# Eight of the last batch's gather one-hots made by the pool engine instead of VectorE

## The chip, the cores and the metric

The kernel runs on one core of one Trainium2 chip. The metric is the device time of one execution in microseconds (us). Besides the matrix engine (TensorE, "PE") the core has VectorE ("DVE"), ScalarE ("ACT"), the pool engine ("POOL") and queues that issue transfers (here mostly the sync queue, "SPq"). The engines run side by side, each its own list of instructions in order, and wait for each other on semaphores.

## The reference

Two layers of a small decoder over x of shape (4, 512, 128), with a context of 154 rows per batch element. Each layer adds a gated cross attention and a gated feed-forward part. Layer 0 is a usual attention of 16 heads and then a mixture of 9 small networks. Layer 1's attention is deformable: every query of every head reads five places ("taps") of the 154 key and value rows, and each place lies between two neighbouring rows:

```python
loc_x = jnp.mod(ref + off + loc, sign_lens[:, None, None, None])
xg = loc_x / (key_len - 1) * 2.0 - 1.0
ix = ((xg + 1.0) * key_len - 1.0) / 2.0
x0 = jnp.floor(ix)
sk = 0.5 * (w0 * _gather_pad0(Kh, i0) + w1 * _gather_pad0(Kh, i1))
sv = 0.5 * (w0 * _gather_pad0(Vh, i0) + w1 * _gather_pad0(Vh, i1))
scores = jnp.einsum('bhqd,bhqkd->bhqk', Qh / math.sqrt(HD), sk)
attn = jax.nn.softmax(scores, axis=-1)
ctx = jnp.einsum('bhqk,bhqkd->bhqd', attn, sv)
```

The change touches only how these rows are gathered, and only for the fourth (last) batch element.

## The kernel before, in words

The program is a list of pieces, written out by hand in the table `ORDER`. Every engine walks that same list and does its own part of each piece: `A...` is layer 0's attention, `F...` its feed-forward part, `G...` layer 1 (`G0` norm and positions, `G1` gathers, `G2a`, `G2b`, `G2c` softmax over taps and the weighted sum, `G3` the output and the last norm and product), `Z...` the last pieces of batch element 3, in halves. The number after the kind is the batch element, numbered from 0. The order of the pieces is thus the order of the work on every engine; waits are on counted semaphores.

**A gather** is a matrix product with a one-hot matrix. One unit `i` (80 in all: 4 batch elements times 4 quads of four heads times 5 taps; batch element 3 has units 60 to 79, the tap is `i % 5`, 0 to 4) goes through these steps:

- The sync queue loads the row numbers of the unit, the same for all 128 partitions, into one of four slots (`RINGS`) of the tile `OHM`/`JBM` (128 x 2048 16-bit numbers, 512 KB). It may do so once TensorE is through with the unit four before. For the rows beyond 128 one tile per quad, `OHR`/`JBR` (128 x 2560), is loaded in the same manner (`load_tails`).
- VectorE, in `onehot(i)`, compares the slot with the partition's own number, in place (line 1056: a tensor_scalar with is_equal), which makes the one-hot matrix and counts `oh_ready`. At tap 0 it does the same for the tail tile (line 1054). In piece `G1` of unit i it first calls `onehot(i + 1)`, then does its own product for unit i.
- TensorE waits for `oh_ready` and for the product of unit i-2 (`gk_used`), and gathers keys and values into half of the tile RING: 32 small products (line 951) and 8 for the tails (line 956).
- ScalarE copies the values away (`GV`, line 690) and counts `gv_ready`. VectorE, which waits for that, multiplies the keys with the query (`prod`, line 1376). After five taps it adds up (`dots`, line 1381).
- For batch element 3 the softmax and the weighted sum go quad by quad (`G2a`, `G2b`, `G2c` at lines 1389 to 1418), between the gathers. For the element before it, `G2c` (lines 1443, 1448, 1462) goes at once over all quads, and falls ahead of the last element's gathers.

The tail of the table is what matters here:

```
G1.2.19 G2a.2.0 G0d.3 G2b.2.0 G2c.2.0-2 G0e.3 G2c.2.3 G1.3.0-5 G2a.3.0 G1.3.6 G2b.3.0 G1.3.7 G2c.3.0 G1.3.8-10
G2a.3.1 G3a.2 G1.3.11 G2b.3.1 G2c.3.1 G1.3.12 G3b.2 G1.3.13-15 G2a.3.2 G1.3.16-18 G2b.3.2 G1.3.19 G2c.3.2 ...
```

POOL's program in this part is short: for each norm one small power (line 516, `rstd`), and at the start of the kernel and of batch elements 2 and 3 some memsets.

Of the kernel before, what the change touches and what calls it, by code (L numbers as in the profile page):

```python
# [8 lines left out]
ALU = mybir.AluOpType  # L9
# [3 lines left out]
B, S, D = 4, 512, 128  # L13
# [8 lines left out]
NK = 5  # L22
HN = H * NK
NQ = 4
UN = NQ * NK
RINGS = 4
# [17 lines left out]
C_ID, C_K0, C_KR, C_LOC, C_REF, C_RANK, C_TAIL, C_VALID, C_N = 0, 128, 129, 130, 134, 214, 222, 223, 224  # L44
# [42 lines left out]
def build(nc, x, ctxT, mask, maskT, kmask, gates, consts, wq, wk, wv, wo, bq_col, bk_col, rows,  # L87
# [9 lines left out]
    with ctx:  # L97
# [6 lines left out]
        def sem(name):  # L104
            return ctx.enter_context(nc.semaphore(name))
# [3 lines left out]
        cst = sb("cst", [128, C_N])  # L109
# [79 lines left out]
        OHM = OHA[:, 0:RINGS * NQ * S].rearrange("p (r j s) -> p r j s", r=RINGS, j=NQ)  # L189
# [148 lines left out]
        jb_in = [sem(f"jb_in{i}") for i in range(RINGS)]  # L338
        jbr_in = [sem(f"jbr_in{i}") for i in range(2)]
        oh_ready = sem("oh_ready")  # L340
        g_ready = sem("g_ready")
        gv_ready = sem("gv_ready")
        gk_used = sem("gk_used")
# [11 lines left out]
        def outputs_at(b, e):  # L355

            return b * (NE + 1) + e + (e >= FB)

        def down_count(k):

            return outputs_at(k // (NC * NE), k // NC % NE) + 1

        def of_quad(a, quad, n):

# [135 lines left out]
        @block.gpsimd  # L500
        def _(pool):
            done = [0]

            def step(ins):

                done[0] += 1
                ins.then_inc(pool_done, 1)
                pool.wait_ge(pool_done, done[0])

            pool.memset(GVf[:, 1024:1672], 0.0).then_inc(pre_pool, 1)  # L510
            step(pool.memset(mhalf[:], -0.5))

            def inverse_root(n):

                pool.wait_ge(var_ready, n + 1)
                pool.tensor_tensor(rstd[:], ve[:], mhalf[:], ALU.pow).then_inc(rstd_ready, 1)  # L516

            step(pool.memset(KA0[:], 1.0))
            pool.nop().then_inc(ka_clear, 1)
            inverse_root(0)  # L520
            pool.wait_ge(qs_ready, 1)
            for t, v in ((one_col, 1.0), (VH, 0.0), (VT, 0.0)):
                step(pool.memset(t[:], v))
            pool.nop().then_inc(pre_pool, 1)
            for t, v in ((r1[32:33, :], 1.0), (W9, 1.0)):
                step(pool.memset(t[:], v))
            step(pool.memset(pick[:], 0.0))
            for p in range(0, RR, 32):
                step(pool.memset(pick[p:p + 1, :], 1.0))
            step(pool.memset(pickT[:], 0.0))  # L530
            for p in range(0, RR, 32):
                step(pool.memset(pickT[p:p + 1, 0, 1:128], 1.0))
                for two in range(2):
                    step(pool.memset(pickT[p:p + 1, 1 + two].rearrange("p (j k) -> p j k", j=4)[:, :, 0:KT + 1 - two], 1.0))
            for n in range(B):
                step(pool.memset(TAB[:, n, 1].rearrange("p a h c -> p (a h c)"), 0.0))
            pool.nop().then_inc(pre_pool, 1)
            step(pool.memset(KA1, 1.0))
            step(pool.memset(OHf[:, n1 + NT * S2 + S:n1 + NT * S2 + 2 * S], 0.0))
            step(pool.memset(OHA[:].bitcast(F32)[:, 0:n0 // 2], 0.0))  # L540
            pool.nop().then_inc(pre_pool, 1)
            for piece in schedule:
                kind, b = piece[0], piece[1]
                if piece in norm_at and norm_at[piece]:
                    inverse_root(norm_at[piece])
                elif kind == "A0b" and b >= 2:

                    pool.wait_ge(st_ready, past[b])
                    pool.wait_ge(rstd_ready, sum(n in norm_at for n in schedule[:schedule.index(piece)]))
                    pool.memset(QAf[32:64], 0.0).then_inc(qa_clear, 1)  # L550
                    pool.wait_ge(qa_clear, b)
                elif kind == "Z1":
                    pool.wait_ge(var_ready, len(norms) + b + 1)
                    pool.tensor_tensor(rstd[:, halves[b]], ve[:, halves[b]], mhalf[:, halves[b]],
                                       ALU.pow).then_inc(rstd_ready, 1)
# [151 lines left out]
        def _(pe):  # L707
# [49 lines left out]
            for piece in schedule:  # L757
# [178 lines left out]
                elif kind == "G1":  # L936
# [4 lines left out]
                    if u == 0:  # L941

                        pe.wait_ge(p_ready, before(piece, "A3"))
                    pe.wait_ge(oh_ready, i + 1)
                    if i >= 2:
                        pe.wait_ge(gk_used, i - 1)
                    o = RING[:, i % 2, :].rearrange("p (t j c) -> p t j c", t=NT, j=NQ)
# [51 lines left out]
        def _(dve):  # L999
# [47 lines left out]
            def onehot(i):  # L1047

                b, u = divmod(i, UN)
                if u % NK == 0:  # L1050

                    k = i // NK
                    dve.wait_ge(jbr_in[k % 2], 64 * (k // 2 + 1))
                    dve.tensor_scalar(OHR[:, k % 2], JBR[:, k % 2], cst[:, C_KR:C_KR + 1], None, ALU.is_equal)
                dve.wait_ge(jb_in[i % RINGS], 16 * (i // RINGS + 1))
                dve.tensor_scalar(OHM[:, i % RINGS], JBM[:, i % RINGS], cst[:, C_K0:C_K0 + 1], None,  # L1056
                                  ALU.is_equal).then_inc(oh_ready, 1)
# [503 lines left out]
```

## Time and profile before

| | |
|---|---|
| median of three runs | 787.9 us (781.84 to 788.59) |
| the profiled execution, its own time | 787.12 us |
| its span, from the first to the last instruction | 785.3 us |
| busy: PE / DVE / ACT / POOL | 587.0 / 485.2 / 256.6 / 41.5 us |
| mean granted TensorE clock | 0.867 of full speed |
| line 1056, VectorE's one-hots | 80 instructions, 59.9 us, 748 ns each |

The span is what the trace covers; the execution's own time is 1.8 us longer. A group of instructions is named by its line, engine, operation and tile; "idle before" is how long the engine stood still just ahead of such instructions, and "<-" names what ended that wait. A busy share is an average over the kernel; what bounds a stretch is read from the chain of work that ended last.

### The profile page before, as it was taken

The numbers are of one execution on the slowest core, as the hardware profiler recorded it, in microseconds if no ns is written. First come the engines' busy times: TensorE is split into PE (matmuls) and PEld (weight loads), VectorE is DVE, ScalarE is ACT, GpSimd is POOL, SyncE is SP. The second block draws the span as 40 slices with busy tenths as digits, with TensorE's granted clock in tenths as the row PEclk, the third lists the DMA queues.
The fourth block names the chain that finished last, engine by engine and source line by source line (L and its number), as shares of the span: only waits on it lengthen the run. The fifth ranks groups of instructions, "written<-read, shape, count | busy, mean of one in ns | idle before, by whom it ended". The sixth has DMA issues, their size and how long they took to land.

```text
span 785.3 us, 14664 instructions
## 1 busy us (share of the span) xinstructions
PE 587.0 (75%) x6028; PEld 416.3 (53%) x6038; DVE 485.2 (62%) x1173; ACT 256.6 (33%) x431; POOL 41.5 (5%) x52
## 2 busy tenths in 40 slices
PE   2354675889987889898969898989498996506724
PEld 1222223566744463687745672778177896406623
DVE  5584662656503754667978551677755377598983
ACT  0001161522372265333515345324164331201101
POOL 2700000020000000002000000000000000000001
PEclk9775596989999999999989999999589999657765
DMA  3491000044000002893400005780000785068600
GB/s 96 98 290 53 13 2 0 27 55 73 6 1 0 1 6 69 237 282 104 73 1 1 14 7 183 215 260 26 0 15 5 227 258 193 5 188 261 206 22 28
DMA packets 40234, 70.72 MB, mean 90 GB/s; under 512 B 9739, under 2 KB 26492, under 8 KB 39964
## 3 DMA queue, kind: packets, MB, share of 16 engines
q1 hardware_dynamic: 30676, 63.64, 29.4%
q10 hardware_dynamic: 9492, 6.14, 2.7%
q8 instruction: 48, 0.79, 0.4%
q14 instruction: 18, 0.15, 0.1%
HBM read 65.82 MB, written 3.95 MB: 89 GB/s over the span
## 4 chain that ended last, share of the span: by engine, by line
PE 49%; DVE 29%; DMA 8%; ACT 7%; issue 4%; POOL 2%; SPq 1%; POOLq 0%; ACTq 0%; DVEq 0%
PE DOWN L752 11%; PE UP L915 9%; PE RING L951 5%; DMA OHA<-scratch_positions 4%; DVE nmax L1242 3%; PE RING L956 3%; DVE xn L1027 2%; DVE OHA L1056 2%; PE RING L823 2%; PE MISC L717 2%; PE MISC L726 2%; PE SUM L738 2%; PE SUM L739 2%; DVE GV L1448 2%; DVE dots L1381 2%
## 5 line engine op out<-in xcount | busy, mean ns | idle before, releaser
L752 PEld LDWEIGHTS DOWN<-W,hT 128*128 128x128 f32 x1152 | 151.5, 194 | 24.1 <-ACT hT L663 3.4
L752 PE MATMUL DOWN<-W,hT 128*128 128x128 f32 x1152 | 153.7, 278 | 2.9 <-DVE acc L1072 2.2
L663 ACT ACTIVATE hT<-UP,b 128x512 f32<-128x512 f32 x144 | 97.9, 687 | 123.9 <-PE UP L915 123.5
L915 PE MATMUL UP<-xnTf,W 128*128 128x512 f16 x432 | 121.6, 395 | 2.3 <-ACT hT L663 1.7
L951 PE MATMUL RING<-TAB,OHA 128*128 128x32 f16 x2560 | 78.1, 179 | 39.4 <-DVE OHA L1056 21.3
L951 PEld LDWEIGHTS RING<-TAB,OHA 128*128 128x128 f16 x2560 | 74.0, 98 | 48.8 <-DVE OHA L1056 27.7
L690 ACT ACTIVATE GV<-RING 128x256 f32<-128x256 f32 x80 | 30.7, 384 | 135.6 <-PE RING L956 120.0
L1056 DVE TENSOR_SCALAR OHA<-OHA,cst 128x2048 f16<-128x2048 bf16 x80 | 59.9, 748 | 15.6 <-DMA OHA<-scratch_positions 14.0
L1242 DVE TENSOR_REDUCE nmax<-RING 128x3 f32<-128x462 f32 (+1 forms) x96 | 53.5, 584 | 22.8 <-PE RING L826 19.1
L915 PEld LDWEIGHTS UP<-xnTf,W 128*128 128x128 f16 x432 | 41.3, 101 | 32.2 <-issue 6.1
L956 PE MATMUL RING<-TAB,OHA 128*128 128x128 f16 x640 | 54.6, 235 | 0.0
L1072 DVE SCALAR_TENSOR_TENSOR acc<-DOWN,W,acc 128x128 f32<-128x128 f32 x128 | 35.9, 343 | 30.1 <-PE DOWN L752 29.7
L516 POOL TENSOR_TENSOR rstd<-ve,mhalf 128x4 f32<-128x4 f32 x15 | 15.1, 1008 | 716.0 <-DVE ve L1024 716.0
L717 PE MATMUL MISC<-cst,xn 128*128 128x128 f32 x60 | 13.7, 370 | 49.8 <-DVE xn L1027 49.7
L1376 DVE TENSOR_TENSOR prod<-RING,Qx 128x256 f32<-128x256 f32 x60 | 25.3, 422 | 39.3 <-ACT GV L690 38.5
L627 ACT ACTIVATE PT<-RING 128x512 f32<-128x512 f32 x54 | 30.9, 598 | 43.5 <-PE RING L849 29.4
L823 PE MATMUL RING<-mb,identb 128*128 128x462 bf16 (+1 forms) x72 | 27.7, 384 | 20.2 <-DVE nmax L1242 11.0
L956 PEld LDWEIGHTS RING<-TAB,OHA 128*128 128x128 f16 x640 | 41.4, 105 | 0.0
L717 PEld LDWEIGHTS MISC<-cst,xn 128*128 128x128 f32 x60 | 9.2, 186 | 53.0 <-DVE xn L1027 40.9
L1027 DVE TENSOR_SCALAR xn<-X,mv,rstd 128x128 f32<-128x128 f32 x60 | 23.0, 557 | 17.0 <-POOL rstd L516 17.0
L1270 DVE RECIPROCAL rden<-MISC 128x16 f32<-128x16 f32 x16 | 4.1, 257 | 43.8 <-PE MISC L865 43.8
L826 PE MATMUL RING<-KA,QAf 128*128 128x154 bf16 x192 | 27.5, 250 | 0.0
(321 smaller groups left out, 802.3 us busy)
## 6 DMA issues: line engine op xcount, KB each, us to landing
OHA<-scratch_positions SPq DMA_DIRECT2D x80, 512.0 KB, 5.3
OHA<-scratch_tail_positions SPq DMA_DIRECT2D x48, 160.0 KB, 4.7
OHA<-scratch_positions SPq DMA_DIRECT2D x16, 160.0 KB, 4.1
hT<-in_w ACTq DMA_DIRECT2D x3, 768.0 KB, 6.4
W<-in_w ACTq DMA_DIRECT2D x3, 768.0 KB
scratch_q_parts<-qs SPq DMA_DIRECT2D x4, 384.0 KB, 2.5
QAf<-scratch_q_parts SPq DMA_DIRECT2D x3, 384.0 KB
X<-in_x ACTq DMA_DIRECT2D x4, 256.0 KB, 5.4
```

Source lines behind the costliest of these rows:

```text
L627: act.activation(PTs[i % PS], RING[:, i % 2, :], ACT.Exp).then_inc(p_ready, 1)
L663: act.activation(hT[:, i % HS, :], UP[:, i % 2, :], ACT.Silu, bias=b1[:, e, c:c + 1], scale=1.0 / W1SCALE).then_inc(h_ready, 1)
L717: last = pe.transpose(MISC[0:width, t * 128:(t + 1) * 128], src[:, t, :], ident)
L752: last = pe.matmul(DOWN[:, n % 2, t * 128:(t + 1) * 128], hT[:, (k + c) % HS, t * 128:(t + 1) * 128], W2[:, e, c, :], start=(c == 0), stop ...
L823: pe.matmul(o, identb[:], mb[:, t, :].unsqueeze(1).broadcast_to((128, n, S2)), start=True, stop=False)
L915: last = pe.matmul(UP[:, i % 2, :], W1[:, pw, e, c * 128:(c + 1) * 128], xnTf[:, b % 2, px], start=(n == 0), stop=(n == 2))
L951: pe.matmul(o[:, t, j, :], OHM[:, i % RINGS, j, t * 128:(t + 1) * 128], TAB[:, b, 0, part, quad * NQ + j, :], start=((j, t, part) == (0, 0 ...
L956: last = pe.matmul(o[:, t], OHR[:, (b * NQ + quad) % 2, n, t * 128:(t + 1) * 128], TAB[:, b, 1, part, quad * NQ:(quad + 1) * NQ, :], start ...
L1027: last = dve.tensor_scalar(xn[:, t, :], X[:, b, t, :], mv[:, t, 0:1], rstd[:, t:t + 1], ALU.subtract, ALU.mult)
L1056: dve.tensor_scalar(OHM[:, i % RINGS], JBM[:, i % RINGS], cst[:, C_K0:C_K0 + 1], None, ALU.is_equal).then_inc(oh_ready, 1)
L1072: last = dve.scalar_tensor_tensor(out=acc[:, t, :], in0=o, scalar=W9[:, b % 2, t, e:e + 1], in1=acc[:, t, :], op0=ALU.mult, op1=ALU.add)
L1242: dve.tensor_reduce(nmax[:, h:h + n, t], RING[:, i % 2, 0:n * S2].rearrange("p (h k) -> p h k", h=n), AX.X, ALU.max, negate=True).then_inc ...
```

## The change

Of the last batch element's 20 units, the eight with tap 1 or 3 (units 61, 63, 66, 68, 71, 73, 76, 78: the second and fourth tap of each quad of heads) get their one-hot from POOL. The same comparison, on the same tile, in place, stands in POOL's program at piece `G1` of the unit two before, with a wait for that unit's load alone. VectorE's `onehot` returns ahead of its wait and its comparison for these units. TensorE waits for the new semaphore `oh_pooled` there, and its counts of `oh_ready` for the others are lowered by the number of pooled units before. The loads, their order and their conditions are the same.

```diff
@@ -338,6 +338,7 @@
         jb_in = [sem(f"jb_in{i}") for i in range(RINGS)]
         jbr_in = [sem(f"jbr_in{i}") for i in range(2)]
         oh_ready = sem("oh_ready")
+        oh_pooled = sem("oh_pooled")
         g_ready = sem("g_ready")
         gv_ready = sem("gv_ready")
         gk_used = sem("gk_used")
@@ -359,6 +360,8 @@
         def down_count(k):
 
             return outputs_at(k // (NC * NE), k // NC % NE) + 1
+
+        pooled = [i for i in range((B - 1) * UN, B * UN) if i % NK in (1, 3)]
 
         def of_quad(a, quad, n):
 
@@ -549,6 +552,11 @@
                     pool.wait_ge(rstd_ready, sum(n in norm_at for n in schedule[:schedule.index(piece)]))
                     pool.memset(QAf[32:64], 0.0).then_inc(qa_clear, 1)
                     pool.wait_ge(qa_clear, b)
+                elif kind == "G1" and b * UN + piece[2] + 2 in pooled:
+                    i = b * UN + piece[2] + 2
+                    pool.wait_ge(jb_in[i % RINGS], 16 * (i // RINGS + 1))
+                    pool.tensor_scalar(OHM[:, i % RINGS], JBM[:, i % RINGS], cst[:, C_K0:C_K0 + 1], None,
+                                       ALU.is_equal).then_inc(oh_pooled, 1)
                 elif kind == "Z1":
                     pool.wait_ge(var_ready, len(norms) + b + 1)
                     pool.tensor_tensor(rstd[:, halves[b]], ve[:, halves[b]], mhalf[:, halves[b]],
@@ -941,7 +949,10 @@
                     if u == 0:
 
                         pe.wait_ge(p_ready, before(piece, "A3"))
-                    pe.wait_ge(oh_ready, i + 1)
+                    if i in pooled:
+                        pe.wait_ge(oh_pooled, pooled.index(i) + 1)
+                    else:
+                        pe.wait_ge(oh_ready, i + 1 - sum(p < i for p in pooled))
                     if i >= 2:
                         pe.wait_ge(gk_used, i - 1)
                     o = RING[:, i % 2, :].rearrange("p (t j c) -> p t j c", t=NT, j=NQ)
@@ -1052,6 +1063,8 @@
                     k = i // NK
                     dve.wait_ge(jbr_in[k % 2], 64 * (k // 2 + 1))
                     dve.tensor_scalar(OHR[:, k % 2], JBR[:, k % 2], cst[:, C_KR:C_KR + 1], None, ALU.is_equal)
+                if i in pooled:
+                    return
                 dve.wait_ge(jb_in[i % RINGS], 16 * (i // RINGS + 1))
                 dve.tensor_scalar(OHM[:, i % RINGS], JBM[:, i % RINGS], cst[:, C_K0:C_K0 + 1], None,
                                   ALU.is_equal).then_inc(oh_ready, 1)
```

POOL, at the end of its program (`rstd` is the power of a norm, `OHA` the tile that holds all one-hot slots, `jb_in` with a number the load into that slot). Before:

```order
L550 MEMSET QAf 32x4096 [waits rstd_ready,st_ready]
L516 TENSOR_TENSOR rstd<-ve,mhalf 128x4 [waits var_ready,qa_clear]
L516 TENSOR_TENSOR rstd<-ve,mhalf 128x4 [waits var_ready] x7
L554 TENSOR_TENSOR rstd<-ve,mhalf 128x2 [waits var_ready] x2
L97 UNCONDITIONAL_BRANCH
```

Now:

```order
L519 TENSOR_TENSOR rstd<-ve,mhalf 128x4 [waits var_ready] x6
L558 TENSOR_SCALAR OHA<-OHA,cst 128x2048 [waits jb_in1]
L558 TENSOR_SCALAR OHA<-OHA,cst 128x2048 [waits jb_in3]
L558 TENSOR_SCALAR OHA<-OHA,cst 128x2048 [waits jb_in2]
L558 TENSOR_SCALAR OHA<-OHA,cst 128x2048 [waits jb_in0]
L558 TENSOR_SCALAR OHA<-OHA,cst 128x2048 [waits jb_in3]
L558 TENSOR_SCALAR OHA<-OHA,cst 128x2048 [waits jb_in1]
L558 TENSOR_SCALAR OHA<-OHA,cst 128x2048 [waits jb_in0]
L558 TENSOR_SCALAR OHA<-OHA,cst 128x2048 [waits jb_in2]
L519 TENSOR_TENSOR rstd<-ve,mhalf 128x4 [waits var_ready]
L562 TENSOR_TENSOR rstd<-ve,mhalf 128x2 [waits var_ready] x2
```

Eight comparisons stand ahead of the last three powers (that of piece G3c of batch element 2 and those of the two halves), each behind nothing but its load.

VectorE, at the first gathers of batch element 3 (line 1443, 1448 and 1462 are the weighted sum of the element before; 1054 the tail one-hot; 1056 the one-hot; 1376 `prod`). Before:

```order
L1443 TENSOR_TENSOR GV<-GV,pos 128x1024 [waits dve_done]
L1054 TENSOR_SCALAR OHA<-OHA,cst 128x2560 [waits jbr_in0,dve_done]
L1056 TENSOR_SCALAR OHA<-OHA,cst 128x2048 [waits jb_in0]
L1448 TENSOR_TENSOR GV<-GV 128x1024
L1448 TENSOR_TENSOR GV<-GV 128x1024 [waits dve_done]
L1462 TENSOR_TENSOR Qx<-GV 128x512 [waits dve_done]
L1056 TENSOR_SCALAR OHA<-OHA,cst 128x2048 [waits jb_in1]
L1376 TENSOR_TENSOR prod<-RING,QAf 128x256 [waits gv_ready,misc_free]
L1056 TENSOR_SCALAR OHA<-OHA,cst 128x2048 [waits jb_in2]
L1376 TENSOR_TENSOR prod<-RING,QAf 128x256 [waits gv_ready]
L1056 TENSOR_SCALAR OHA<-OHA,cst 128x2048 [waits jb_in3]
L1376 TENSOR_TENSOR prod<-RING,QAf 128x256 [waits gv_ready]
```

Now:

```order
L1456 TENSOR_TENSOR GV<-GV,pos 128x1024 [waits dve_done]
L1065 TENSOR_SCALAR OHA<-OHA,cst 128x2560 [waits jbr_in0,dve_done]
L1069 TENSOR_SCALAR OHA<-OHA,cst 128x2048 [waits jb_in0]
L1461 TENSOR_TENSOR GV<-GV 128x1024
L1461 TENSOR_TENSOR GV<-GV 128x1024 [waits dve_done]
L1475 TENSOR_TENSOR Qx<-GV 128x512 [waits dve_done]
L1389 TENSOR_TENSOR prod<-RING,QAf 128x256 [waits gv_ready,misc_free]
L1069 TENSOR_SCALAR OHA<-OHA,cst 128x2048 [waits jb_in2]
L1389 TENSOR_TENSOR prod<-RING,QAf 128x256 [waits gv_ready] x2
```

The comparisons in slots 1 and 3 (units 61 and 63) are gone from between the products; the one in slot 2 stays. The eight comparisons are the only instructions that left VectorE, and nothing moved on TensorE, ScalarE or the sync queue.

## Rows read from the trace of the kernel before

**Rows 1.** Two stretches: busy PE, PEld, DVE, ACT, POOL (instructions); PE clock, DMA share, GB/s.

```profile
693.00:701.00 8.00, 0.00 (x0) 0.00 (x0) 7.86 (x5) 0.00 (x0) 0.00 (x0) 0.50 0.79 243
701.00:765.00 64.00, 35.89 (x813) 32.12 (x813) 56.29 (x106) 9.01 (x25) 0.00 (x0) 0.69 0.53 164
```

**Rows 2.** Groups of VectorE's instructions, 701 to 765 us: busy us, mean ns, idle before.

```profile
L1056 DVE TENSOR_SCALAR OHA<-OHA,cst 128x2048 f16<-128x2048 bf16 x20 | 15.0, 748 | 0.2
L1376 DVE TENSOR_TENSOR prod<-RING,QAf 128x256 f32<-128x256 f32 x20 | 8.4, 421 | 5.5 <-ACT GV L690 5.4
...
L1381 DVE TENSOR_REDUCE dots<-prod 128x160 f32<-128x1280 f32 x4 | 5.9, 1486 | 0.1
L1054 DVE TENSOR_SCALAR OHA<-OHA,cst 128x2560 f16<-128x2560 bf16 x4 | 3.5, 879 | 0.0
```

**Rows 3.** Chain that ended last, in order of time (start us, us): first and last of six one-hots.

```profile
706.00 0.67 DVE OHA L1056
...
744.76 0.75 DVE OHA L1056
```

**Rows 4.** A POOL memset in the groups: busy us, mean ns.

```profile
L538 POOL MEMSET OHA<- 128x2464 bf16 x1 | 2.2, 2155 | 0.2 <-POOL TAB L536 0.2
```

**Rows 5.** Two VectorE lines, whole span: duration ns min/median/max.

```profile
L1027 DVE TENSOR_SCALAR xn<-X,mv,rstd x60: 328/342/3677, 13.6 to 768.2; 128x128 f32<-128x128 f32 x60
...
L1135 DVE COPY VT<-cst x4: 236/988/997, 29.3 to 31.6; 32x4 f32<-32x4 f32 x4
```

**Rows 6.** Order of time, VectorE and POOL at the norm of 160 us.

```profile
160.26 4.25 DVE L1027 TENSOR_SCALAR xn<-X,mv,rstd 128x128 f32<-128x128 f32 x4 [1.12 <-POOL rstd L516]
160.35 3.50 POOL L550 MEMSET QAf<- 32x4096 f32 x1
```

**Rows 7.** Order of time at the start of the kernel, POOL and VectorE.

```profile
28.49 0.42 DVE L1130 TENSOR_TENSOR VC<-UP,brow 128x256 f32<-128x256 f32 x1
28.54 3.99 POOL L536 MEMSET TAB<- 128x1024 f16 x4
...
29.29 3.25 DVE L1135 COPY VT<-cst 32x4 f32<-32x4 f32 x4
...
35.47 3.52 POOL L540 MEMSET OHA<- 128x4096 f32 x1
...
36.58 1.41 DVE L1242 TENSOR_REDUCE nmax<-RING 128x3 f32<-128x462 f32 x2 [4.03 <-PE RING L826]
```

**Rows 8.** Order of time, POOL beside VectorE in the last norms.

```profile
777.76 0.60 DVE L1488 TENSOR_SCALAR xn<-X,mv,rstd 128x128 f32<-128x128 f32 x2
777.93 0.72 POOL L554 TENSOR_TENSOR rstd<-ve,mhalf 128x2 f32<-128x2 f32 x1 [0.70 <-DVE ve L1484]
```

**Rows 9.** Order of time, VectorE alone, 693 to 702 us.

```profile
693.09 4.62 DVE L1443 TENSOR_TENSOR GV<-GV,pos 128x2048 f32<-128x2048 f32 x2
697.75 2.29 DVE L1448 TENSOR_TENSOR GV<-GV 128x2048 f32<-128x2048 f32 x1
```

**Rows 10.** Order of time, sync queue: loads of table rows for units 60 to 63.

```profile
689.27 2.07 SPq L389 DMA_DIRECT2D OHA<-scratch_positions  x3
...
695.05 0.42 SPq L389 DMA_DIRECT2D OHA<-scratch_positions  x1
```

**Rows 11.** DMA issues by line, 688 to 756 us: KB each, median us to landing.

```profile
OHA<-scratch_positions SPq DMA_DIRECT2D x20, 512.0 KB, 5.5
```

**Rows 12.** Order of time, TensorE: ends of units 62 and 64, start of 66; end of 74, start of 78.

```profile
709.30 0.90 PE L956 MATMUL RING<-TAB,OHA 128*128 128x128 f16 x8
...
712.61 0.61 PE L956 MATMUL RING<-TAB,OHA 128*128 128x128 f16 x8
...
716.66 1.02 PE L951 MATMUL RING<-TAB,OHA 128*128 128x32 f16 x32 [1.22 <-DVE OHA L1056]
...
741.32 1.01 PE L956 MATMUL RING<-TAB,OHA 128*128 128x128 f16 x8
...
749.44 1.06 PE L951 MATMUL RING<-TAB,OHA 128*128 128x32 f16 x32
```

## The prediction, made before the changed kernel was run

> **What bounds the kernel now.** I read the busy times by stretch first, then the groups of VectorE's instructions in the last batch element's gathers, then the chain of work that ended last, and at the end POOL's rows. From 693 to 701 us VectorE is busy for 7.86 of 8 us and nobody else works; from 701 to 765 us, which holds the 20 units of the change and their softmax, it is busy for 56.29 of 64 us, TensorE for 35.89 at a mean granted clock of 0.69 of full speed (between its two levels, 1.2 and 2.4 GHz), and POOL for 0.00 [rows 1]. So VectorE sets this stretch, with 7.7 us of slack, of which 5.4 us is waiting for gathered values (`prod` behind ScalarE's copy) [rows 2]. The one-hots of line 1056 are its largest group: 20 of 748 ns, 15.0 us [rows 2]. The chain that ended last runs over VectorE through most of the stretch. Six of the eight one-hots that the change moves lie on it, as pieces of 0.67 to 0.76 us [rows 3]; units 63 and 78 don't.
>
> **What the change removes.** Eight one-hots of 748 ns leave VectorE: 6.0 us of its time. On the path are six pieces: 0.67 + 5 x 0.75 = **4.4 us** [rows 3]. That is my value for the gain; the bounds are 4.4 and 6.0 us.
>
> **What it adds.** POOL gets eight comparisons of 2048 elements per partition. Its own time is free: it has nothing else before the norm at 766 us, and a power that would queue behind them is needed only then. TensorE's new wait replaces the old one, and what queues behind it (the next gathers, and in turn ScalarE's copy and `prod`) is what queued before. The edits of the wait counts cost nothing, since the number of waits is the same. Two things can cost time: how long POOL takes, and what it does to VectorE.
>
> *How long one takes.* The trace has no such operation on POOL. The nearest row is its memset of 2464 16-bit elements, 2155 ns, so 0.87 ns each [rows 4]; 2048 of them take 1.8 us. That only writes. A comparison reads as well; if reading and writing went one after the other, it would be 3.6 us. POOL's only other kind of row is a power, 0.72 us for 128x2 [rows 8], which is all arithmetic and tells nothing of a stream. I take **2.2 us**, nearer the memset, since it streams the same kind of elements; the ends are 1.8 and 3.6. In every case it is 2.4 to 5 times what VectorE needs.
>
> *What it does to VectorE.* This is the term that decides, and the trace speaks to it. The scalings of a norm have a median of 342 ns over 60 and a longest of 3677 ns [rows 5]. At the norm of 160 us the four of them take 4.25 us instead of 1.4 at most, while POOL's memset runs for 3.50 us beside them [rows 6]. At the start of the kernel four copies of 32x4, the quickest of them 236 ns [rows 5], take 3.25 us beside POOL's four memsets [rows 7]. So such an instruction of VectorE doesn't slow down: it stands still until POOL's instruction ends. Others pass freely: an addition with one operand in PSUM takes 0.42 us, and two reductions from PSUM 1.41 us beside a memset of 3.52 us [rows 7]. The one-hot itself (16-bit in, 16-bit out, both in SBUF, 0.25 ns per element by the step from 748 to 879 ns for 512 more elements [rows 2]) is of the kind that stands still. Not shown is the third kind, a product or sum with both operands in SBUF (lines 1443, 1448, 1389, 1404 to 1418), beside a POOL instruction that reads and writes. I take it that they stand still too, since they take two streams out of SBUF while POOL takes one. For that kind the bounds are no delay and the whole of POOL's instruction; both are worked out below.
>
> The page "SBUF — State Buffer" of the Trainium skill, section "Who interferes with whom", says that a VectorE instruction with two SBUF inputs contends with a GpSimd instruction that reads SBUF, that one in a two-port mode contends with any, and that whichever starts first holds the shared ports to its end. By it the sum is the one I make; without it for the two-input kind the sum would be that of the second rival.
>
> **The sum.** Passes 1 and 2 (units 61 and 63): their numbers are loaded by the issues at 689.27 and 695.05 us and land about 5.5 us later, near 695.5 and 700.5 [rows 10, 11]. VectorE is then in an unbroken run of sums and products in SBUF, 4.62 us, 2.29 us and on [rows 9]. Each pass stops it for the whole 2.2 us: 4.4 us. Passes 3 to 8: VectorE goes on until it comes to an instruction of the blocked kinds. It has 7.7 us idle, 8.4 us of `prod` and 5.9 us of `dots` [rows 1, 2] in 64 us, together a third of the time, so I let 0.7 us of each pass be free (one `prod` of 0.42 and a piece of a wait): 1.5 us each, 9.0 us. Together 13.4 us lost, less 4.4 us gained: **+9.0 us**.
>
> *Late one-hots.* "Two units ahead" is only as early as the load. Unit 66 may be loaded when unit 62 is through, at 710.2 us; it lands near 715.7 and POOL is ready at 717.9, while TensorE took it up at 716.66: 1.2 us late [rows 11, 12]. Unit 78: unit 74 ends at 742.33, ready at 750.0 against 749.44: 0.6 us [rows 12]. Where VectorE is stopped, these 1.8 us lie inside its delay; I count them at nothing there, and in full where it is not stopped. The cover is the stop itself.
>
> *The clock.* Eight tail products take 0.61 us at full clock and 0.90 to 1.01 at half [rows 12], 0.4 us per unit. If more idling put all 20 units at the low level, that would be 20 x 0.4 x (0.69 - 0.5)/0.5 = 3.0 us at most [rows 1]; the same in the other direction 5 us. TensorE mostly waits, so I take nothing.
>
> The profiled execution took 787.12 us, 0.8 under the median of the three runs (787.9). So the forecast is 787.1 + 9.0 = **796 us**.
>
> **The rivals.**
> 1. *No exclusion* (the other side: not slower). POOL's memsets only wrote; a pass of another kind might interleave. For it: beside the power of 0.72 us at 777.93 two scalings on VectorE took 0.60 us, as usual [rows 8], though such a small operation hardly touches SBUF. Against it: the memset rows, on 16-bit and 32-bit tiles. It decides if VectorE's instructions keep their durations beside the passes. Time: -4.4 + 1.8 late = -2.6, so 784.5 us; without the lateness 782.7, and with TensorE more at the high clock perhaps 780. Chance 0.20.
> 2. *Only the kinds that the memsets stop* (one-hots, scalings and copies), not the two-operand ones. Passes 1 and 2 then meet only the one-hots at 701 us; I count 1 us for both. In each of the other six, a one-hot of VectorE comes about every third microsecond and waits about 1 us. -4.4 + 1 + 6 = +2.6, so 790 us. Chance 0.17.
> 3. *POOL too slow for the ring*: above some 4 us per pass, the one-hots come after TensorE is ready each time. At 5 us: the two first 10, the six others 4.3 each, less 4.4, is +31, 818 us. For it: nothing; against it: the memset row. Chance 0.06.
>
> The forecast, both kinds stopped with a pass between 1.8 and 3.6 us, has the remaining 0.57. Its own range: at 1.8 us 2 x 1.8 + 6 x 1.1 - 4.4 = +5.8, 793 us; at 3.6 us 7.2 + 17.4 - 4.4 = +20, 807 us. That the change doesn't do what it says is no rival here: the order of both engines shows it.
>
> **How the numbers follow.** A measurement of this kernel tells about 1% (7.9 us) from no change. Faster by over 1% needs more than the whole of the removed 6.0 us and the clock on top: 0.04. Within 1%: the rest of the first rival (0.17), most of the second (0.14), and the forecast with a pass under 2.1 us (0.15): 0.46. Slower: 0.50. The range takes in the forecast's own, the second rival and the first down to 783.5: 783.5 to 807.5 us. That leaves out the third rival, the lowest part of the first, and a little at the top.
>
> **What would show it.** In the changed kernel's profile POOL has eight rows of one form at the new line, and their mean is my 2.2 us or not; if they include waiting for VectorE, the shortest counts. The products and sums at 693 to 706 us (2.3 us each before) are drawn out by a pass for two of them, if the two-operand kind is stopped; if they stay at 2.3 us it is the second rival, and if VectorE's other one-hots stay at 0.75 us it is the first. `prod` and `dots` keep 0.42 and 1.49 us in every case. TensorE's wait for the pooled one-hot shows at units 66 and 78. The end of the stretch, 765 us before, moves by the change of the total; nothing after it should differ. I am wrong if the passes take under 1.5 us, which would bring even the full exclusion near +4, or if VectorE runs on beside them.

## The result and the profile after

The changed kernel took 811.83 us (median of four, 808.6 to 819.57) against 787.31 us before (median of four, 781.84 to 788.59): +24.5 us. The ratio of the means is 1.0339, 95% interval 1.025 to 1.0429, so the change is slower; by that ratio the loss is 26.7 us. The profiled execution took 819.57 us, the longest of the four, its span 817.8 us. The forecast was 796 us with a range to 807.5: the right side and the right kind of mechanism, but a much too small size. An execution is now and then slowed down as a whole; the ratios leave such executions out, and of the copies (e9) only such a one was profiled, so its stage is not used.

Part of that profile's excess comes from ahead of the change: in the traces of all these kernels, which are the same up to there, POOL's power in the norm before the gathers starts anywhere from 658.69 to 670.21 us. So for single profiles I also use the **length of the stage**: from the start of that power (664.17 us in the trace of before) to the start of the one after the gathers (766.38), 102.2 us before. Both ends and the passes between them in the order of time, POOL alone, of the kernel after (start us, us):

```profile
668.90 1.01 POOL L519 TENSOR_TENSOR rstd<-ve,mhalf 128x4 f32<-128x4 f32 x1 [80.22 <-DVE ve L1035]
701.34 13.57 POOL L558 TENSOR_SCALAR OHA<-OHA,cst 128x2048 f16<-128x2048 bf16 x2 [31.43 <-DMA OHA<-scratch_positions]
725.85 5.61 POOL L558 TENSOR_SCALAR OHA<-OHA,cst 128x2048 f16<-128x2048 bf16 x1 [10.94 <-DMA OHA<-scratch_positions]
733.66 5.44 POOL L558 TENSOR_SCALAR OHA<-OHA,cst 128x2048 f16<-128x2048 bf16 x1 [2.20 <-DMA OHA<-scratch_positions]
...
799.16 1.04 POOL L519 TENSOR_TENSOR rstd<-ve,mhalf 128x4 f32<-128x4 f32 x1 [19.63 <-DVE ve L1035]
```

The stage is 130.3 us now, +28.1, and what follows it is as long as before (18.6 us against 18.9). A **pass** of POOL, one of its eight comparisons, takes 5.44 us, not 2.2. The first of all lasted 7.60 us: it began together with a sum of VectorE (2.29 us, two operands in SBUF), and the excess of 2.16 us is about the length of that sum. I read it as POOL waiting for VectorE, so POOL can be the one that stands still, too.

Where VectorE's time went: its groups from 700 to 800 us (busy us, mean ns, idle before), of the kernel after:

```profile
L1069 DVE TENSOR_SCALAR OHA<-OHA,cst 128x2048 f16<-128x2048 bf16 x12 | 29.4, 2447 | 0.0
L1389 DVE TENSOR_TENSOR prod<-RING,QAf 128x256 f32<-128x256 f32 x20 | 8.4, 420 | 9.5 <-ACT GV L698 9.3
L1417 DVE TENSOR_TENSOR QAf<-QAf,sm 128x80 f32<-128x80 f32 x4 | 6.3, 1587 | 0.1
L1394 DVE TENSOR_REDUCE dots<-prod 128x160 f32<-128x1280 f32 x4 | 5.9, 1486 | 0.1
L1456 DVE TENSOR_TENSOR GV<-GV,pos 128x1024 f32<-128x1024 f32 x1 | 4.6, 4634 | 0.0
L1065 DVE TENSOR_SCALAR OHA<-OHA,cst 128x2560 f16<-128x2560 bf16 x4 | 3.9, 978 | 0.0
...
L1402 DVE TENSOR_TENSOR dots<-dots,QAf 128x160 f32<-128x160 f32 x4 | 2.4, 590 | 0.0
```

The same sums and products in the kernel before, where lines 1456, 1417 and 1402 are 1443, 1404 and 1389 (the first in order of time, the others as groups from 701 to 765 us):

```profile
700.07 1.23 DVE L1443 TENSOR_TENSOR GV<-GV,pos 128x1024 f32<-128x1024 f32 x1
...
L1389 DVE TENSOR_TENSOR dots<-dots,QAf 128x160 f32<-128x160 f32 x4 | 1.3, 316 | 0.0
...
L1404 DVE TENSOR_TENSOR QAf<-QAf,sm 128x80 f32<-128x80 f32 x4 | 1.0, 242 | 0.1
```

The twelve one-hots that VectorE kept take 29.4 us instead of 12 x 0.748 = 9.0: +20.4. The small products of line 1417 are +5.4, line 1456 +3.4, line 1402 +1.1, the tail one-hot +0.4: together +30.7 us, less the removed 6.0. VectorE also waits 3.9 us longer for gathers (9.3 against 5.4 [rows 2]). That is +28.6 us, and the stage grew by 28.1. `prod` and `dots` kept their durations to the nanosecond or two.

How single instructions are drawn out, VectorE and POOL in order of time, kernel after:

```profile
734.81 2.65 DVE L1417 TENSOR_TENSOR QAf<-QAf,sm 128x80 f32<-128x80 f32 x1
...
738.20 1.48 DVE L1426 TENSOR_TENSOR GV<-GV,QAf 128x1280 f32<-128x1280 f32 x1
...
741.52 5.44 POOL L558 TENSOR_SCALAR OHA<-OHA,cst 128x2048 f16<-128x2048 bf16 x1 [2.42 <-DMA OHA<-scratch_positions]
741.57 5.93 DVE L1069 TENSOR_SCALAR OHA<-OHA,cst 128x2048 f16<-128x2048 bf16 x1
```

The one-hot of 741.57 ends at 747.50; its own 0.75 us begin near 746.8, where POOL's pass (to 746.96) ends. The product of line 1417 is different: it ends at 737.46, while POOL's pass of 733.66 goes on to 739.10, and the product of line 1426 runs beside the rest of it at its usual 1.48 us. Since its own time is 0.24 us, the product of line 1417 began near 737.2. A product of two SBUF operands is thus let go some 3.6 us into the pass, a one-hot only at its end.

### The profile page after: what moved, and what is told of

Read it like the earlier page. It is cut to its first block, busy times and chain, and to the rows that moved or that the text cites. A ratio compares the mean times of both kernels' runs of the same rounds, so it can differ in the third digit from the quotient of the medians.

```text
span 817.8 us, 14674 instructions
## 1 busy us (share of the span) xinstructions
PE 587.5 (72%) x6038; PEld 416.9 (51%) x6038; DVE 511.3 (63%) x1165; ACT 256.8 (31%) x431; POOL 87.9 (11%) x60
## 3 DMA queue, kind: packets, MB, share of 16 engines
q1 hardware_dynamic: 30676, 63.64, 28.6%
## 4 chain that ended last, share of the span: by engine, by line
PE 47%; DVE 31%; DMA 8%; ACT 6%; issue 4%; POOL 2%; SPq 1%; POOLq 0%; ACTq 0%; DVEq 0%
PE DOWN L760 10%; PE UP L923 8%; PE RING L962 4%; DMA OHA<-scratch_positions 4%; DVE OHA L1069 4%; DVE nmax L1255 3%; PE RING L967 3%; DVE xn L1038 2%; PE SUM L747 2%; PE SUM L746 2%; DVE GV L1456 2%; PE MISC L725 2%; PE RING L831 2%; PE MISC L734 2%; DVE GV L1461 2%
## 5 line engine op out<-in xcount | busy, mean ns | idle before, releaser
L962 PEld LDWEIGHTS RING<-TAB,OHA 128*128 128x128 f16 x2560 | 74.8, 98 | 79.8 <-DVE OHA L1069 36.1
L1069 DVE TENSOR_SCALAR OHA<-OHA,cst 128x2048 f16<-128x2048 bf16 x72 | 74.3, 1032 | 16.9 <-DMA OHA<-scratch_positions 15.3
L698 ACT ACTIVATE GV<-RING 128x256 f32<-128x256 f32 x80 | 30.7, 383 | 169.5 <-PE RING L967 144.8
L967 PE MATMUL RING<-TAB,OHA 128*128 128x128 f16 x640 | 56.8, 241 | 0.3 <-issue 0.3
L1085 DVE SCALAR_TENSOR_TENSOR acc<-DOWN,W,acc 128x128 f32<-128x128 f32 x128 | 35.9, 343 | 28.7 <-PE DOWN L760 28.2
L558 POOL TENSOR_SCALAR OHA<-OHA,cst 128x2048 f16<-128x2048 bf16 x8 | 46.4, 5797 | 63.3 <-DMA OHA<-scratch_positions 63.3
L967 PEld LDWEIGHTS RING<-TAB,OHA 128*128 128x128 f16 x640 | 42.8, 107 | 0.5 <-issue 0.5
```

Source lines behind the costliest of these rows:

```text
L558: pool.tensor_scalar(OHM[:, i % RINGS], JBM[:, i % RINGS], cst[:, C_K0:C_K0 + 1], None, ALU.is_equal).then_inc(oh_pooled, 1)
L962: pe.matmul(o[:, t, j, :], OHM[:, i % RINGS, j, t * 128:(t + 1) * 128], TAB[:, b, 0, part, quad * NQ + j, :], start=((j, t, part) == (0, 0 ...
L967: last = pe.matmul(o[:, t], OHR[:, (b * NQ + quad) % 2, n, t * 128:(t + 1) * 128], TAB[:, b, 1, part, quad * NQ:(quad + 1) * NQ, :], start ...
L1085: last = dve.scalar_tensor_tensor(out=acc[:, t, :], in0=o, scalar=W9[:, b % 2, t, e:e + 1], in1=acc[:, t, :], op0=ALU.mult, op1=ALU.add)
```

## The experiments

Two theories. **A, exclusion**: VectorE stands still while POOL works on SBUF. **B, lateness**: a pass of 5.4 us is too long for the ring of four slots, and TensorE waits for POOL's one-hots. **Relief** is what VectorE gains by having eight one-hots less to make; a **shadow pass** is an operation of POOL on a tile whose contents nobody reads any more. The table has all runs but e8, which only has durations to read; the ratio is against the kernel before on the same chip, with its 95% interval, the stage as above.

| run | ratio | stage, us |
|---|---|---|
| the change | 1.0339 (1.025 to 1.0429) | 130.3, +28.1 |
| e4, nobody makes the eight | 0.995 (0.9916 to 0.9985) | 96.5, -5.7 |
| e1, shadow passes | 1.0419 (1.0347 to 1.0491) | 137.7, +35.5 |
| e2, shadow, TensorE waits | 1.0414 (1.0358 to 1.0471) | 135.1, +32.9 |
| e3, shadow memsets | 1.039 (1.0334 to 1.0447) | 131.0, +28.8 |
| e6, the later six | 1.0199 (1.015 to 1.0248) | 121.8, +19.6 |
| e7, the first two | 1.0107 (1.0033 to 1.018) | 108.2, +6.0 |
| e5, half width | 1.0037 (1.0001 to 1.0073) | 105.0, +2.8 |
| e10, half width, other half undone | 1.0019 (0.9985 to 1.0053) | 102.0, -0.2 |
| e9, copies | 1.0064 (1.0031 to 1.0097) | not used |

### Relief alone (e4)

```diff
-                    pool.wait_ge(jb_in[i % RINGS], 16 * (i // RINGS + 1))
-                    pool.tensor_scalar(OHM[:, i % RINGS], JBM[:, i % RINGS], cst[:, C_K0:C_K0 + 1], None,
-                                       ALU.is_equal).then_inc(oh_pooled, 1)
+                    pass
...
-                        pe.wait_ge(oh_pooled, pooled.index(i) + 1)
+                        pe.wait_ge(jb_in[i % RINGS], 16 * (i // RINGS + 1))
```

> The eight comparisons are left out altogether: neither VectorE nor POOL makes them, and TensorE multiplies with the loaded numbers as they lie in the slot (so the last batch element's gathers for taps 1 and 3 are not computed). Both theories expect the relief alone: VectorE has 6.0 us less to do, of which the prediction put 4.4 us on the path: 787.3 - 4.4 = 783 us, and at most 6 us less, 781. If it is 787, the relief was never worth anything and the whole of POOL's passes is a net cost.

In this run TensorE multiplies with row numbers in place of one-hots, so the gathers of the eight units are not computed.

Measured: 782.35 against 786.03 us, 0.995, that is 3.9 us (1.2 to 6.6 by the interval; the stage is shorter by 5.7). The prediction's 4.4 us lies well inside, and more than the 6.0 us that these eight instructions take, 0.8%, could hardly be had. VectorE's wait for gathers in this run, which is needed below:

```profile
L1387 DVE TENSOR_TENSOR prod<-RING,QAf 128x256 f32<-128x256 f32 x20 | 8.4, 421 | 6.8 <-ACT GV L696 6.6
```

### Passes without relief (e1), and with TensorE's wait (e2)

e1, against the changed kernel (left out: `shadow_in` and `shadow_out`, two views of the tile hT, which is free once layer 0's last products are done):

```diff
+                    if i == pooled[0]:
+                        pool.wait_ge(down_free, B * (NE + 1))
+                        step(pool.memset(shadow_out[:, 0:NQ * S], 1.0))
+                    else:
+                        pool.wait_ge(oh_pooled, pooled.index(i))
                     pool.wait_ge(jb_in[i % RINGS], 16 * (i // RINGS + 1))
-                    pool.tensor_scalar(OHM[:, i % RINGS], JBM[:, i % RINGS], cst[:, C_K0:C_K0 + 1], None,
+                    pool.tensor_scalar(shadow_out, shadow_in, cst[:, C_K0:C_K0 + 1], None,
                                        ALU.is_equal).then_inc(oh_pooled, 1)
...
-                if i in pooled:
-                    return
```

The first shadow pass also waits until the tile is free and fills it once (1.81 us, long before the gathers). TensorE waits for `oh_ready` alone, as before; e2 adds to that:

```diff
+                    if i in pooled:
+                        pe.wait_ge(oh_pooled, pooled.index(i) + 1)
```

> VectorE makes all one-hots as before; POOL does the same eight comparisons, at the same loads, on a tile that nobody uses any more, and nobody waits for them. Theory A (exclusion: VectorE stands still while POOL reads and writes SBUF) expects the loss of the change plus the relief that is missing here: 24.5 + 4.4, so about 816 us, with one-hots and products of two SBUF operands drawn out to 3 to 6 us. Theory B (the one-hots come too late for TensorE, because a pass of 5.4 us is longer than the ring allows) expects no loss: 787 us, and VectorE's durations as before.

> As the shadow run, but TensorE also waits for POOL's comparison of each of the eight units. Theory A expects nearly the same as without that wait, 0 to 4 us more (the late one-hots lie inside the time that VectorE stands still): 816 to 820 us. Theory B expects the loss to appear only here: 787 + 25 to 30 = 812 to 817 us, while the run without the wait stays at 787.

Measured: 820.46 and 818.87 us against 786.03. Passes whose result nobody waits for cost 4.2%, about as much as the change and the missing relief together; TensorE's wait adds nothing that can be seen (1.0419 and 1.0414, with intervals of 0.6 to 0.7% to either side). Theory B can't be the main cause, since nobody waits for POOL in e1. e1 less the relief is 1.0419 - 0.005 = 1.037, within the interval of the change; by the stages the change costs 28.1 + 5.7 = 33.8 us without its relief, e1 35.5. Three groups of VectorE's (busy us, mean ns, idle before), then the order of time, e1:

```profile
L1458 DVE TENSOR_TENSOR GV<-GV,pos 128x1024 f32<-128x1024 f32 x1 | 4.6, 4636 | 0.0
L1404 DVE TENSOR_TENSOR dots<-dots,QAf 128x160 f32<-128x160 f32 x4 | 4.4, 1109 | 0.0
L1407 DVE TENSOR_TENSOR QAf<-QAf,sm 128x80 f32<-128x80 f32 x4 | 3.9, 969 | 0.1
```

```profile
727.42 11.28 POOL L565 TENSOR_SCALAR hT<-hT,cst 128x2048 f16<-128x2048 bf16 x2 [12.60 <-DMA OHA<-scratch_positions]
728.43 4.97 DVE L1071 TENSOR_SCALAR OHA<-OHA,cst 128x2048 f16<-128x2048 bf16 x1
733.32 0.40 DVE L1391 TENSOR_TENSOR prod<-RING,QAf 128x256 f32<-128x256 f32 x1
733.65 3.50 DVE L1404 TENSOR_TENSOR dots<-dots,QAf 128x160 f32<-128x160 f32 x1
```

The one-hot stands until the first pass is over (727.42 + 5.44 = 732.86) and runs to 733.40; the second pass lasts 0.3 us longer than an undisturbed one, and the next product with two SBUF operands (0.32 us) stands for 3.2 us of it, `prod` for nothing. The two engines hold each other up on tiles that have nothing to do with each other.

### Passes that only write (e3)

```diff
-                    pool.tensor_scalar(shadow_out, shadow_in, cst[:, C_K0:C_K0 + 1], None,
-                                       ALU.is_equal).then_inc(oh_pooled, 1)
+                    pool.memset(shadow_out, 0.0).then_inc(oh_pooled, 1)
```

This is against e1; `shadow_out` is 6272 elements wide here, so that a memset lasts 5.33 us.

> As the shadow run, but POOL's eight comparisons are memsets of 6272 16-bit elements, by 0.87 ns each 5.4 us long, so as long as the comparison but without reading. If every pass stops both kinds of VectorE's instructions for its whole length, it is as slow as the shadow run, about 816 us. If products and sums with two SBUF operands are stopped only by POOL's reading, these keep their durations (1.49, 0.24, 0.32 us) and only one-hots are drawn out: the loss is smaller, 10 to 22 us, so 797 to 809 us. Theory B expects 787 us.

Measured: 818.11 us, 1.039. VectorE's groups (busy us, mean ns, idle before):

```profile
L1070 DVE TENSOR_SCALAR OHA<-OHA,cst 128x2048 f16<-128x2048 bf16 x20 | 37.7, 1885 | 0.2
L1068 DVE TENSOR_SCALAR OHA<-OHA,cst 128x2560 f16<-128x2560 bf16 x4 | 9.5, 2370 | 0.0
L1390 DVE TENSOR_TENSOR prod<-RING,QAf 128x256 f32<-128x256 f32 x20 | 8.3, 418 | 5.4 <-ACT GV L704 5.4
...
L1403 DVE TENSOR_TENSOR dots<-dots,QAf 128x160 f32<-128x160 f32 x4 | 1.3, 314 | 0.0
L1457 DVE TENSOR_TENSOR GV<-GV,pos 128x1024 f32<-128x1024 f32 x1 | 1.2, 1226 | 0.0
...
L1406 DVE TENSOR_TENSOR QAf<-QAf,sm 128x80 f32<-128x80 f32 x4 | 1.0, 242 | 0.1
```

The split is sharp: the three kinds that the reading passes of e1 draw out, to means of 4636, 1109 and 969 ns, keep 1226, 314 and 242 ns beside passes that only write. All the loss sits in one-hots: 37.7 against 15.0 us and the tail ones 9.5 against 3.5 [rows 2], together +28.7 us, where the stage grew by 28.8. VectorE's wait for gathers is 5.4 us, as before. But my expectation that the loss would shrink with it was wrong. VectorE meets a one-hot within 3 us anyway, and what the products no longer wait, the one-hot does. So which kinds are stopped decides the rows, hardly the time: stopping one-hots alone and stopping both kinds cost nearly the same when a pass is this long.

### What a pass costs on POOL (e8)

> The kernel before, with ten operations of POOL behind the end of VectorE's work, on a dead tile, one after the other (so the time is longer by their sum, and only their durations count): memset of 4096 f32; the comparison as in the change, 2048 bf16 to f16 in place; the same with 1024; not in place; bf16 to bf16; 2048 f32; with a constant instead of the per-partition number; a multiplication instead of the comparison; a copy; a memset of 2048 f16. If the 5.4 us are the plain price of a comparison's stream, the undisturbed comparison takes 5.44 us and half of it 2.8. If they are waiting for VectorE, it takes 1.8 to 2.5 us here. If the price is that of 16-bit conversion or of working in place, f32 or the form not in place is much shorter; if it is that of the comparison, the multiplication and the copy are shorter.

Order of time, POOL alone, behind the last work of VectorE (the first of the ten, a memset, is not shown):

```profile
782.48 5.46 POOL L570 TENSOR_SCALAR hT<-hT,cst 128x2048 f16<-128x2048 bf16 x1
788.03 2.84 POOL L571 TENSOR_SCALAR hT<-hT,cst 128x1024 f16<-128x1024 bf16 x1
790.97 5.43 POOL L572 TENSOR_SCALAR hT<-hT,cst 128x2048 f16<-128x2048 bf16 x1
796.49 5.43 POOL L573 TENSOR_SCALAR hT<-hT,cst 128x2048 bf16<-128x2048 bf16 x1
802.02 5.43 POOL L574 TENSOR_SCALAR hT<-hT,cst 128x2048 f32<-128x2048 f32 x1
807.54 5.36 POOL L575 TENSOR_SCALAR hT<-hT 128x2048 f16<-128x2048 bf16 x1
812.99 5.44 POOL L576 TENSOR_SCALAR hT<-hT,cst 128x2048 f16<-128x2048 bf16 x1
818.50 1.89 POOL L577 CAST hT<-hT 128x2048 f16<-128x2048 bf16 x1
820.45 1.80 POOL L578 MEMSET hT<- 128x2048 f16 x1
```

The 5.44 us are the undisturbed price: 2.53 ns for each further element (5.43 - 2.84 over 1024) and 0.25 us besides. The type (bf16, f16, f32), working in place and the comparison (the multiplication of L576 takes 5.44) make no difference, and the per-partition number next to none (5.36 without it). Of the operations tried, only the two without arithmetic are cheap: the copy, which reads and writes as many elements, 1.89 us, the memset 1.80. My nearest row, a memset, was of the wrong kind.

### Do the passes add up (e6, e7)

```diff
-        pooled = [i for i in range((B - 1) * UN, B * UN) if i % NK in (1, 3)]
+        pooled = [i for i in range((B - 1) * UN, B * UN) if i % NK in (1, 3)][2:]
```

and `[:2]` for e7.

> Units 61 and 63 go back to VectorE, the other six stay with POOL. The prediction had the first two cost their full length, since they fall into an unbroken run of products and sums in SBUF: by that 2 x 5.4 of the loss goes, and the result is 811.8 - 10.9 + about 1 of relief = 802 us. If all passes cost the same it is 811.8 - 28.4/4 + 1 = 806 us.

> Only units 61 and 63 are made by POOL. Their full length: 787 + 10.9 - 1 = 797 us. If all passes cost the same: 787 + 7.1 - 1 = 793 us. With the run before it tells whether the two parts add up to the whole change (+24.5).

Measured: 800.48 and 790.6 us against 784.56, ratios of 1.0199 and 1.0107. The excesses add up: 2.0% and 1.1% make 3.1%, near the 3.4% of the whole. Between the two ways of sharing out the loss the runs don't decide. The later six cost +15.9 us by the medians and +19.6 of stage, where my figures were +14.6 and +18.4; the first two cost +6.0 us by both (the ratio says +8.4), where my figures were +9.9 and +6.1. VectorE's rows in e7 have 5.1 us more in one-hots, 3.4 in line 1456 and 0.4 in the tail one-hot, together 8.9 us of stopping for two passes of 5.44, and two one-hots less, 1.5.

### Shorter passes (e5, e10, e9)

e5 lets POOL make two of the four heads (`OHM[:, i % RINGS, 0:2]`) and VectorE the other two, with TensorE waiting for both; e10 is the changed kernel with POOL's pass cut to these two heads and nobody making the rest; e9 replaces the comparison:

```diff
-                    pool.tensor_scalar(OHM[:, i % RINGS], JBM[:, i % RINGS], cst[:, C_K0:C_K0 + 1], None,
-                                       ALU.is_equal).then_inc(oh_pooled, 1)
+                    pool.tensor_copy(OHM[:, i % RINGS], JBM[:, i % RINGS]).then_inc(oh_pooled, 1)
```

> POOL makes only the first two of the four heads' one-hots in each of the eight units (1024 of 2048 elements) and VectorE the other two. A pass should take 2.8 us if the price is per element. The relief is about half, 2 us. If a pass costs its whole length wherever it falls, the loss is half of 24.5 + 3.9 = 28.4, so 14 less 2: +12, 799 us. If each pass has some 1.9 us for free (5.44 less 28.4/8 = 3.55), the loss is 8 x 0.9 less 2: +5, 792 us. Lateness for TensorE plays no part in either.

> The changed kernel, but POOL compares only the first two of the four heads in each of the eight units and nobody the other two (these are not computed): a pass of 2.84 us with the whole relief. The prediction's sum gives 2 x 2.84 + 6 x 2.14 - 4.4 = +14.1, a ratio of 1.018. If only what exceeds some 2 us counts, it is 8 x 0.6 - 3.9 = +1, a ratio of 1.001; with the half-width run (1.0037, half of the relief) it also tells what the half relief was worth.

> The changed kernel, but POOL's eight passes are plain copies of the slot, 2048 bf16 to f16 in place, which took 1.89 us when undisturbed (so the one-hots of the eight units are not computed, and their gathers are wrong). It puts the prediction's other terms to the test at a pass length near the 2.2 us it took. By its sum (the two first passes in full, 0.7 us of each of the others free, 4.4 us of relief): 2 x 1.9 + 6 x 1.2 - 4.4 = +6.6, a ratio of 1.008. By what the half-width run showed (a pass of 2.8 us costs only 0.6 us) a pass of 1.9 us costs nothing, and the relief of 3.9 us stays: a ratio of 0.995, as with no passes at all.

Measured: 1.0037, 1.0019 and 1.0064; none of the three is faster than the kernel before, though e10 leaves out half of each of the eight one-hots and e9 all of them. In e5 that is +2.9 us, where I had +12 and +5: the first is refuted, the second lies inside the interval (+0.1 to +5.7). In e10 the prediction's sum (1.018) is refuted and the other figure (1.001) fits. In e9 it is the other way: the prediction's sum (1.008) fits and 0.995 is refuted. Halving the pass takes away most of the loss: in e10 1.0019 - 0.995 = 0.7%, 5.4 us for eight passes of 2.84 us, 0.7 us each. In the change it is 24.5 + 3.9 = 28.4 us, 3.6 us for each pass of 5.44. The copies, still shorter at 1.89 us, cost 0.64 + 0.5 = 1.1%, 9 us, 1.1 us each. With the interval of each ratio about 0.3% to either side, 0.7% and 1.1% are not clearly different; clear is that the copies are not free, so that a fixed free share of some 2 us per pass is refuted. Order of time, e9:

```profile
734.53 1.98 POOL L558 CAST OHA<-OHA 128x2048 f16<-128x2048 bf16 x1 [5.56 <-DMA OHA<-scratch_positions]
734.67 2.38 DVE L1068 TENSOR_SCALAR OHA<-OHA,cst 128x2048 f16<-128x2048 bf16 x1
```

and e5, where a pass meets `dots`:

```profile
713.73 2.84 POOL L558 TENSOR_SCALAR OHA<-OHA,cst 128x1024 f16<-128x1024 bf16 x1 [9.71 <-DMA OHA<-scratch_positions]
713.73 0.42 DVE L1387 TENSOR_TENSOR prod<-RING,QAf 128x256 f32<-128x256 f32 x1
...
714.18 1.49 DVE L1392 TENSOR_REDUCE dots<-prod 128x160 f32<-128x1280 f32 x1
715.70 1.15 DVE L1067 TENSOR_SCALAR OHA<-OHA,cst 128x1024 f16<-128x1024 bf16 x1
```

In e9 the load lands just ahead of a one-hot, which then stands for 1.6 us; in e5 it lands at `prod` and `dots`, which don't stand, and only some 0.7 us are left. I read from such rows that what a short pass costs is set by where it falls in VectorE's order; no run tests this by itself. Pass and placement move together: the stops shift the loads, which set the next pass.

## Why the prediction was wrong

- **How long one takes**: this is the step that failed. The prediction had 2.2 us with ends of 1.8 and 3.6; measured are 5.44, beside VectorE as well as without it (e8). The upper end, "reading and writing one after the other", was worked out from a row without arithmetic, and the copy of e8, 1.89 us, shows that reading adds next to nothing and that the arithmetic is what costs. The row that I put aside, a power of 0.72 us for two elements per partition, was the only one with arithmetic, and by it nothing could be excluded above. The third rival (over 4 us, "for it: nothing", chance 0.06) had 5 us as its example and gave 818 us: the right length, but its reason, one-hots too late for TensorE, carries little of the loss (below).
- **What it does to VectorE**: right in kind. One-hots stand still; so do products and sums of two SBUF operands, which the trace of before could not show. For these I took the whole pass; the rows of after have 3.6 us of 5.44. The first two passes were to draw out two of the sums at 693 to 706 us: one was drawn out (line 1456), the second pass met a one-hot. The rule of the Trainium skill's page "SBUF — State Buffer", section "Who interferes with whom", that two SBUF inputs contend with a GpSimd instruction that reads and not with one that only writes, agrees with the 1226, 314 and 242 ns of e3 against the 4636, 1109 and 969 ns of the same lines' work in e1. That the ports are held for the whole instruction, as the same section says, does not agree for these products, by the 737.46 against 739.10 us above; the measurement decides.
- **The sum**: a second term was mis-sized too. With the true length it gives 2 x 5.44 + 6 x 4.74 - 4.4 = +34.9 against +24.5 (stage +28.1). The free share, nothing for the first two passes and 0.7 us for each of the others, was too small at this length: 28.4 us for eight passes leaves 1.9 us of each free, the stage 1.2. At 2.84 us it was too small as well: +14.1 said, +1.5 measured (e10). At 1.89 us the sum fits, +6.6 said and +5.0 measured (e9). Where the free part comes from, the early release of products and VectorE's waits among others, is argued and not measured. The two errors partly cancel, and the first is the larger.
- **The relief**: 4.4 us said, 3.9 measured (e4).
- **Late one-hots**: the prediction had units 66 and 78 late, by 1.8 us in all, and counted them at nothing where VectorE is stopped. In the change TensorE waited three times for POOL, at units 66, 68 and 73, 11.1 us (idle before, in brackets):

```profile
731.52 1.04 PE L962 MATMUL RING<-TAB,OHA 128*128 128x32 f16 x32 [3.88 <-POOL OHA L558]
...
739.15 1.04 PE L962 MATMUL RING<-TAB,OHA 128*128 128x32 f16 x32 [4.04 <-POOL OHA L558]
...
759.90 0.96 PE L962 MATMUL RING<-TAB,OHA 128*128 128x32 f16 x32 [3.16 <-POOL OHA L558]
```

What VectorE felt of it is at most the 3.9 us that it waited longer for gathers. With the relief alone (e4) it waits 6.6 us, 1.2 more than before, because it reaches `prod` sooner; so 9.3 - 6.6 = 2.7 us of the loss may be lateness. Its split was not measured.
- **The clock**: taken at nothing. The mean granted level in the stretch of the gathers fell from 0.69 [rows 1] to 0.63. No run separates it, but in this stretch a slower TensorE could delay VectorE only through its waits for gathers, so it shares those same 3.9 us; in e3, at a level of 0.65, these waits were the 5.4 us of before.
- **Rivals**: "no exclusion" is refuted by the drawn-out one-hots of every run with passes. "Only the kinds that the memsets stop" is refuted by the products of e1 and of the change. The range was too narrow since both ends of the unknown length came from one kind of row.

No version in these runs that computes the result beats the kernel before. Even passes that stop nobody would give back only the 3.9 us of e4.

## What to carry to other kernels

Before work goes to POOL, ask two prices: its own duration for that very kind of operation (measured here at 7.3 times VectorE's, 5.44 against 0.748 us), and what VectorE does meanwhile. If VectorE is the bound and spends its time on 16-bit one-hots, scalings or copies within SBUF, and on products of two SBUF operands, then much of POOL's time comes out of VectorE's (here 28.4 us of 43.5), and "POOL is idle" is no argument. A row of the trace where a memset draws out a scaling to 3.7 us is the warning, and a shadow run (the same operation on a tile that nobody reads, nobody waiting) measures it directly.

## What the runs showed of the hardware

A tensor_scalar on POOL (comparison or multiplication; bf16, f16 or f32) costs 2.53 ns per element and partition and 0.25 us besides, a copy or memset about 0.9 ns per element (e8). VectorE's 16-bit one-hot waited for the end of POOL's pass, whether that read and wrote (the change, 741.57 us) or only wrote (e3, a mean of 1885 instead of 748 ns). A product of two SBUF operands waited for about the first 3.6 of 5.44 us of a pass that reads (line 1417), and not at all for a memset (e3, 1226 and 314 ns). `prod`, which has one operand in SBUF, and the reduction `dots` never waited (420 and 1486 ns in the change). POOL waited likewise, by my reading of its first pass: that lasted 7.60 us (7.42 in e1) beside VectorE's sum of 2.29, while the memset at the same place in e3 took 5.33.
